# An own buffer for one chunk's turned queries, and the last chunk's weighted sum computed transposed, in a two-layer attention and convolution block

## What was changed

Three things change. Chunk 0's turned queries go to `q_kept[:, 0, :]` instead of `qT`, its 16 transfers are issued four at a time over four rounds of SyncE's loop, after the store of another chunk, and `transpose_q(2)` waits for none of them. The last chunk's weighted sum is computed transposed, token rows of x against exp(k), straight into the two banks of `ps_sT`, and the sum so far is added by a product of `acc` with a diagonal of alpha; the sum of exponentials gets five narrow products of its own (`ps_z`), and the last `accumulate`, two transposes and the diagonal of z go. The value bias, masked by head in SBUF ahead of time, enters as one more product into `ps_mt`. `qs_most` moves from SBUF to PSUM.

```diff
--- before.py
+++ after.py
@@ -98,7 +98,6 @@
         q_sb = work[:, 2 * T:4 * T].rearrange("p (u a d) -> p u a d", u=2, d=DH)
         q_tok = work[:, 2 * T:4 * T].rearrange("p (u t c) -> p u t c", u=2, t=NT)
         qT = work[:, 4 * T:6 * T].rearrange("p (u n) -> p u n", u=2)
-        qT_by_tile = [qT[:, u, :].rearrange("p (j t b) -> p t j b", t=NT, b=SQ) for u in range(2)]
         ws = sb("ws", [P, 2, NH, C], F32R)
         WS = ws[:, :, :, :]
         MThl = ws[:, :, :, :].rearrange("p s h c -> p (s h c)")[:, 0:2 * C].rearrange("p (s c) -> p s c", s=2)
@@ -106,6 +105,7 @@
         xhl = sb("xhl", [P, 2, 2, NH, T], F32R)
         qhl = sb("qhl", [P, 2, 2 * T], F32R)
         q_kept = sb("q_kept", [P, 2, T])
+        q_turned = [q_kept[:, 0, :] if g < PLAIN else qT[:, g % 2, :] for g in range(NCH - 2)]
         qhl_tok = qhl[:, :, :].rearrange("p u (t s c) -> p u t s c", t=NT, s=2)
         xt = sb("xt", [P, 2 * NT * S1C])
         xt_v = xt[:, :].rearrange("p (u t c) -> p u t c", u=2, t=NT)
@@ -143,9 +143,9 @@
         DEVS, D2S = (sm[:, n:n + 2, :] for n in (0, 4))
         pz = bn[:, :, :, :].rearrange("p h c s -> p (h c s)")[:, 0:C]
         spread = pz[:, :].rearrange("p (h c) -> p h c", h=NH)
-        z_diag = gram[:, HID:2 * HID]
+        alpha_diag = gram[:, HID:2 * HID]
         bn_rest = bn[:, :, :, :].rearrange("p h c s -> p (h c s)")[:, C:]
-        qs_last, qs_rows, qs_most = (bn_rest[:, n:n + 1] for n in range(3))
+        qs_last, qs_rows = (bn_rest[:, n:n + 1] for n in range(2))
         qinv = bn_rest[:, NCH:NCH + 2 * NT * HEADS].rearrange("p (u a) -> p u a", u=2)
 
         NADSQ, ADSQ, DEVSQ, MEANX = SVAR, D2, DEV, VAR1
@@ -186,12 +186,12 @@
         ps_q, ps_k = ([ps[:, :, w * HID:(w + 1) * HID] for ps in ps_qk] for w in range(2))
         ps_qT, ps_kmax, ps_krow = PS[:, 4, :], PS[:, 7, 2 * P:3 * P], PS[:, 7, 3 * P:4 * P]
         ps_qT_by_tile = ps_qT.rearrange("p (i t b) -> p t i b", t=NT, b=SQ)
-        ps_S = [PS[:, 4 + (NCH - 1 - g) % 2, 0:S1C] for g in range(NCH - 1)] + [PS[:, 0, 0:S1C]]
-        ps_gram, ps_qs = PS[:, 6, 0:2 * HID], PS[:, 1, 0:1]
-
-        def spilt(u, count):
-
-            return 16 * (P // SQ) * (count + (NT - 1 if u < PLAIN else 0))
+        ps_S = [PS[:, 4 + (NCH - 1 - g) % 2, 0:S1C] for g in range(NCH - 1)]
+        ps_gram, ps_qs, ps_z = PS[:, 6, 0:2 * HID], PS[:, 2, 0:1], PS[:, 3, 0:2]
+
+        def spilt(g):
+
+            return 16 * (P // SQ) * (g // 2 + 1 - (g % 2 < PLAIN))
 
         def by_tile(g, n):
 
@@ -200,8 +200,9 @@
         def tiles(g, n):
             return n if g < PLAIN else n.rearrange("p (t i b) -> p t i b", t=NT, b=SQ)
 
+        ps_qs_most = PS[:, 2, 8:9]
         ring = [PS[:, n, :] for n in (4, 5, 6, 7)]
-        ps_sT, ps_ctx = [PS[:, 3, 0:P], PS[:, 2, 0:P]], PS[:, 7, 0:P]
+        ps_sT, ps_ctx = [PS[:, 0, 0:P], PS[:, 1, 0:P]], PS[:, 7, 0:P]
         ps_mt, ps_gm = PS[:, 5, 0:C], PS[:, 3, 0:C]
         ps_wb = [PS[:, 2, 0:C], PS[:, 3, 0:C]]
         ps_gmean1, ps_dev1, ps_hid, ps_const = PS[:, 0, 0:NH], PS[:, 0, 8:8 + NH], PS[:, 0, 16:17], PS[:, 0, 24:24 + NH]
@@ -214,7 +215,7 @@
         ps_mu = PS[:, 7, 3 * P:4 * P]
         ps_ymean, ps_yvar = PS[:, 4, 64:64 + NH], PS[:, 6, 2 * HID:2 * HID + NH]
         ps_vbias = PS[:, 6, 0:P]
-        ps_gram_last = PS[:, 6, 3 * HID:4 * HID]
+        ps_gram_last = PS[:, 1, 3 * HID:4 * HID]
 
 
         x_in = [sem(f"x_in{n}") for n in range(len(pieces))]
@@ -228,7 +229,7 @@
         xdev_ready, wh_ready, wl_ready = (sem(n) for n in ("xdev_ready", "wh_ready", "wl_ready"))
         nm_ready, spread_ready, vbias_ps, vbias_ready = (
             sem(n) for n in ("nm_ready", "spread_ready", "vbias_ps", "vbias_ready"))
-        krow_ready, zdiag_ready = sem("krow_ready"), sem("zdiag_ready")
+        krow_ready, diag_ready, z_ps, vmask_ready = (sem(n) for n in ("krow_ready", "diag_ready", "z_ps", "vmask_ready"))
         xlog_ready, ylog_ready, ypow_ready, log1_ready = (sem(n) for n in ("xlog_ready", "ylog_ready", "ypow_ready", "log1_ready"))
 
         xt_in = [sem(f"xt_in{u}") for u in range(2)]
@@ -240,7 +241,7 @@
         S_ps, acc_done, q_shift = (sem(n) for n in ("S_ps", "acc_done", "q_shift"))
         q_exp, q_inv, qn_ready, qh_ready, ql_ready = (sem(n) for n in ("q_exp", "q_inv", "qn_ready", "qh_ready", "ql_ready"))
         qT_ps, qT_sb, gram_ps = sem("qT_ps"), sem("qT_sb"), sem("gram_ps")
-        q_st = [sem(f"q_st{u}") for u in range(2)]
+        q_st, q_st_plain = [sem(f"q_st{u}") for u in range(2)], sem("q_st_plain")
 
         sT_ps, sT_act, sT_dve, ctx_ps, ctxm_ready, mt_ps = (
             sem(n) for n in ("sT_ps", "sT_act", "sT_dve", "ctx_ps", "ctxm_ready", "mt_ps"))
@@ -314,14 +315,18 @@
 
             def spill(g):
                 sp.wait_ge(qT_back, g + 1)
+                rows = q_dram[g].rearrange("(j a) (i n) -> i a j n", a=DH, n=P)
                 for i in range(P // SQ):
-                    src = qT[SQ * i:SQ * (i + 1), g % 2, :].rearrange("a (j n) -> a j n", n=P)
-                    if g < PLAIN:
-                        for t in range(NT):
-                            sp.dma_start(q_dram[g].rearrange("(j a) (t i b) -> i t a j b", a=DH, t=NT, b=SQ)[i, t],
-                                         src[:, :, SQ * t:SQ * (t + 1)]).then_inc(q_st[g % 2], 16)
-                    else:
-                        sp.dma_start(q_dram[g].rearrange("(j a) (i n) -> i a j n", a=DH, n=P)[i], src).then_inc(q_st[g % 2], 16)
+                    sp.dma_start(rows[i], q_turned[g][SQ * i:SQ * (i + 1), :].rearrange("a (j n) -> a j n", n=P))\
+                      .then_inc(q_st[g % 2], 16)
+
+            def spill_plain(i):
+                if i == 0:
+                    sp.wait_ge(qT_back, 1)
+                rows = q_dram[0].rearrange("(j a) (t i b) -> i t a j b", a=DH, t=NT, b=SQ)
+                src = q_turned[0][SQ * i:SQ * (i + 1), :].rearrange("a (j t b) -> a j t b", t=NT, b=SQ)
+                for t in range(NT):
+                    sp.dma_start(rows[i, t], src[:, :, t, :]).then_inc(q_st_plain, 16)
 
             def load_queries(n):
                 if n >= 6:
@@ -347,12 +352,15 @@
             sp.dma_start(se_dram, se_w[1][:, 0:J // 2, :]).then_inc(se_bounced, 16)
             for g in range(NCH - 2):
                 load_tokens(g + 2)
-                if g >= 1:
+                if g > PLAIN:
                     spill(g - 1)
-
-
+                if PLAIN <= g < PLAIN + P // SQ:
+                    spill_plain(g - PLAIN)
+
+
+            sp.wait_ge(q_st_plain, 16 * NT * (P // SQ))
             for u in range(2):
-                sp.wait_ge(q_st[u], spilt(u, NCH // 2 - 2))
+                sp.wait_ge(q_st[u], spilt(NCH - 6 + u))
             sp.wait_ge(qk_ps, NCH - 1)
             load_queries(0)
             sp.wait_ge(xl_ready, 2 * NCH - 5)
@@ -367,7 +375,7 @@
             sp.wait_ge(qT_ps, 2)
             load_queries(5)
             for u in range(2):
-                sp.wait_ge(q_st[u], spilt(u, NCH // 2 - 1))
+                sp.wait_ge(q_st[u], spilt(NCH - 4 + u))
             sp.wait_ge(se_bounced, 16)
             for n in range(6, PAIRS - 1):
                 load_queries(n)
@@ -466,6 +474,9 @@
                 low_q(g)
                 if g + 3 < NCH:
                     low(g + 3, 0)
+                if g == NCH - 4:
+                    pool.wait_ge(vbias_ready, 1)
+                    gp.tensor_tensor(vbias[:, :], vbias[:, :], headmask[:, :], ALU.mult).then_inc(vmask_ready, 1)
             scale_q(NCH - 1)
 
 
@@ -587,6 +598,8 @@
 
             def copy_qT(g):
                 act.wait_ge(qT_ps, g - (NCH - 2) + 1)
+                if g == NCH - 2:
+                    act.wait_ge(q_st_plain, 16 * NT * (P // SQ))
                 if g == NCH - 1:
                     ins = sc.activation(q_kept[:, 1, :], ps_qT, ACT.Copy, accum_out=qs_last)
                 else:
@@ -622,9 +635,12 @@
                 rescale(g)
 
             high_q(NCH - 2)
+            act.wait_ge(negmax_ready, NCH)
+            rescale(NCH - 1)
             copy_row(NCH - 1)
             exp_k(NCH - 1)
-            rescale(NCH - 1)
+            act.wait_ge(alpha_ready, NCH)
+            sc.activation(alpha_diag, ident[:, :], ACT.Copy, scale=alpha[:, (NCH - 1) % 2:(NCH - 1) % 2 + 1]).then_inc(diag_ready, 1)
             exp_q(NCH - 1)
             copy_qT(NCH - 2)
 
@@ -633,8 +649,6 @@
                 sc.activation(q_pairs[n][:, :, 0, :], q_raw[n], ACT.Copy).then_inc(mixh_act, 1)
 
 
-            act.wait_ge(acc_done, NCH)
-            sc.activation(z_diag, ident[:, :], ACT.Copy, scale=acc[:, C:C + 1]).then_inc(zdiag_ready, 1)
             act.wait_ge(sT_ps, 1)
             sc.activation(sT[:, 0, :], ps_sT[0], ACT.Copy, scale=RR[:, 0:1]).then_inc(sT_act, 1)
             copy_qT(NCH - 1)
@@ -842,21 +856,32 @@
             product_S(NCH - 2, range(NT - 1, NT))
             gram_matrix(NCH - 2)
             transpose_back(NCH - 2)
-            product_S(NCH - 1)
+            pe.wait_ge(ek_ready, NCH)
```

(49 more changed lines are left out.)

## The program it belongs to

```python
def _L0_conv_ref(x, qkv_w, conv_w, conv_b, gamma, beta):     # linear attention
    qkv = einsum('oc,bchw->bohw', qkv_w, x).reshape(B, 3, HEADS, DIM_HEAD, N)
    q, k, v = qkv[:, 0], qkv[:, 1], qkv[:, 2]
    q = softmax(q, axis=-2) * scale            # over the 32 features of a head
    k = softmax(k, axis=-1)                    # over the N = 128*128 pixels
    v = v / N
    context = einsum('bhdn,bhen->bhde', k, v)
    out = einsum('bhde,bhen->bhdn', context, q)
    y = einsum('oc,bchw->bohw', conv_w, out) + conv_b
    return instance_norm(y) * gamma + beta

def _L1_conv_ref(x, w_conv, w_se1, w_se_out):                # adapted 1x1 convolution
    hid = silu(mean(x) @ w_se1.T)
    w_b = w_conv + (hid @ w_se_out.T).reshape(B, O, C)
    return einsum('bihw,boi->bohw', x, w_b)

x = x + _L0_conv_ref(group_norm(x), ...)       # x: (8, 256, 128, 128) f32, 4 heads of 32
x = x + _L1_conv_ref(group_norm(x), ...)
```

## Where the time went without the edit

| | us |
|---|---|
| time, median of 3 runs (lowest, highest) | 397.5 (396.97, 397.75) |
| time of the profiled execution | 397.85 |
| its span on the slowest core, core 4 | 396.1 |
| spans of cores 0 to 7 | 394.9, 391.2, 394.8, 395.9, 396.1, 395.0, 393.1, 394.9 |
| TensorE busy / VectorE busy / ScalarE busy / GpSimd busy | 332.8 / 309.4 / 243.7 / 244.0 |

### Profiler output for the unedited kernel

One profiled execution on the slowest core, in us unless ns is written; L12 is line 12 of the kernel. 1 busy time (PEld: TensorE's weight loads), 2 busy tenths in 40 slices (PEclk: granted clock), 3 DMA queues, 4 the chain that ended last, 5 costly groups with the idle time before them and its releaser, 6 DMA issues.

```text
span 396.1 us, 5932 instructions; the slowest of 8 cores (391.2 to 396.1 us)
## 1 busy us (share of the span) xinstructions
PE 332.8 (84%) x1999; PEld 291.8 (74%) x1999; DVE 309.4 (78%) x561; ACT 243.7 (62%) x433; POOL 244.0 (62%) x215
## 2 busy tenths in 40 slices
PE   0000069995999999999999998999999999999997
PEld 0000059884999999999999997788887888888885
DVE  3677776956799988988998887778893677777775
ACT  1000425883888889888888864789994344444441
POOL 3000012675899999999999975899993345445451
PEclk9999997996999999999999999999999999999999
DMA  7999969134455545455555449776570345445445
GB/s 201 323 340 346 333 199 242 60 77 127 118 161 159 157 139 135 140 151 161 160 160 142 133 140 263 242 266 227 159 160 2 146 172 213 192 180 213 182 191 212
DMA packets 51630, 72.50 MB, mean 183 GB/s; under 512 B 6288, under 2 KB 37904, under 8 KB 51344
## 3 DMA queue, kind: packets, MB, share of 16 engines
q1 hardware_dynamic: 51600, 72.12, 57.8%
HBM read 47.47 MB, written 25.69 MB: 185 GB/s over the span
## 4 chain that ended last, share of the span: by engine, by line
PE 76%; SPq 12%; DMA 5%; DVE 4%; POOL 1%; issue 1%; ACT 1%; DVEq 1%
PE PS L979 22%; PE PS L763 19%; PE PS L794 13%; PE PS L882 11%; SPq L302 8%; DMA x_sb<-x 4%; PE PS L802 3%; SPq L321 2%; PE PS L717 2%; SPq L306 1%; PE PS L771 1%; PE PS L746 1%; PE PS L956 1%; PE PS L775 1%; DVE bn L1039 1%
## 5 line engine op out<-in xcount | busy, mean ns | idle before, releaser
L763 PE MATMUL PS<-wqk,xhl 128*128 128x256 f32 x744 | 98.8, 288 | 0.0
L763 PEld LDWEIGHTS PS<-wqk,xhl 128*128 128x128 f32 x744 | 92.7, 191 | 0.2 <-issue 0.2
L979 PE MATMUL PS<-xhl,ws 128*128 128x512 f32 (+1 forms) x378 | 84.7, 386 | 0.0
L449 POOL TENSOR_TENSOR xhl<-work,xhl 128x512 fp32r<-128x512 f32 x59 | 76.3, 1293 | 7.3 <-ACT xhl L546 4.9
L979 PEld LDWEIGHTS PS<-xhl,ws 128*128 128x128 f32 x378 | 70.2, 188 | 14.3
L514 POOL TENSOR_TENSOR xhl<-x_sb,xhl 128x512 fp32r<-128x512 f32 x32 | 41.9, 1309 | 49.8 <-ACT xhl L695 45.4
L695 ACT ACTIVATE xhl<-x_sb 128x512 fp32r<-128x512 f32 x62 | 39.0, 632 | 45.1 <-PE PS L979 45.1
L794 PE MATMUL PS<-xt,work 128*128 128x258 f32 x256 | 65.7, 385 | 0.3 <-ACT work L569 0.3
L1239 DVE SCALAR_TENSOR_TENSOR x_sb<-PS,sm,x_sb 128x512 f32<-128x512 f32 (+1 forms) x65 | 46.0, 742 | 20.7 <-PE PS L979 20.6
L546 ACT ACTIVATE xhl<-x_sb,sm 128x512 fp32r<-128x512 f32 x63 | 44.8, 714 | 21.2 <-PE PS L763 11.9
L794 PEld LDWEIGHTS PS<-xt,work 128*128 128x128 f32 x256 | 44.7, 194 | 6.5 <-ACT work L569 0.5
(11 more groups left out here) (223 smaller groups left out, 582.1 us busy)
## 6 DMA issues: line engine op xcount, KB each, us to landing
xt<-x_tok SPq DMA_DIRECT2D x32, 512.0 KB, 4.2
x<-x_sb SPq DMA_DIRECT2D x31, 512.0 KB, 2.6
x_sb<-x SPq DMA_DIRECT2D x12, 1024.0 KB, 21.4
q_dram<-work SPq DMA_DIRECT2D x116, 64.0 KB, 3.0
work<-q_dram SPq DMA_DIRECT2D x8, 512.0 KB, 5.6
xt<-q_dram SPq DMA_DIRECT2D x6, 512.0 KB, 5.8
x_sb<-x SPq DMA_DIRECT2D x5, 512.0 KB, 19.4
work<-se_w SPq DMA_DIRECT2D x4, 512.0 KB, 7.4
```

Of the source, the lines that this page charges most:

```text
L449: gp.tensor_tensor(xhl[:, g % 2, 1, h, :], x_mid[:, h, :], xhl[:, g % 2, 0, h, :].bitcast(F32), ALU.subtract).then_inc(xl_ready, 1)
L763: last = mm(ps_qk[g % 2][:, t, :], xhl[:, g % 2, b, h, t * P:(t + 1) * P], wqk[:, a, h, :], start=(n == 0), stop=(n == len(PARTS) * NH - 1))
L979: last = mm(final(n, o, cols), WS[:, a, h, o * P:(o + 1) * P], parts[:, b, h, cols], start=(h == halves[0] and m == 0), stop=(h == halves[ ...
```

## Expected

TensorE sets the attention stage's pace, 5.31 us a chunk. Core 4 gains 7.6 - 0.7 = 6.9 us with the passage at 0; less 0.3 for another slowest core, 397.5 - 6.6 = 390.9 us, range 388.8 to 393.4.

## Measured

The kernel now needs 1.6% less time.

| | before | after |
|---|---|---|
| time, median of 4 runs each (lowest, highest), us | 397.54 (396.97, 397.75) | 391.01 (390.75, 408.46) |
| ratio, 95% interval | | 0.9839 (0.9822 to 0.9856) |
| slowest core of the profiled execution, its span, us | core 4, 396.1 | core 2, 389.1 |
| spans of cores 0 to 7, us | 391.2 to 396.1 | 388.8, 387.7, 389.1, 388.0, 387.4, 388.6, 386.9, 388.5 |

A forecast was written before the change was run, and what follows sets the result against it.

The forecast's parts named there:

- The size of the wait: Attention stage, core 4: two late projections lose 6.23 + 1.36 = 7.6 us; the change takes this wait away.
- The late landings: SyncE's rounds with four pieces of chunk 0 in the attention stage: 0.7 us left for transfers landing late.
- SyncE's round: Attention stage: one load, four stores and four pieces of chunk 0, nine transfers at 0.64 us, need 5.8 us.
- The slowest core: Whole kernel: other cores lost less, so another may be slowest in the new kernel; 0.3 us more off the gain.
- The passage: After attention: more products against an accumulation, two transposes and a diagonal saved; 0 us, give or take 0.8.
- The narrow TensorE products: Passage: about ten narrow records at 0.15 us each stand ahead of the context, with the bias product.
- The last step of the queries' mean: Passage: 1.31 us for one column while GpSimd works on SBUF; about 1 us less with an operand in PSUM.
- The other side: Stores delayed 1.5 us in each of four rounds, clock 1.5 us more, passage loses 0.8: 398.2 us; chance of slower 0.02.

## Looking back

### Why the prediction was right in its sum, and what in it was off

**The main cause.** The kernel before stored chunk 0's turned queries with 16 transfers out of a buffer that chunk 2 needs again. Issuing them took SyncE 10.3 us, VectorE stood 5.6 us until the last had landed, TensorE stood 5.0 of 10 us behind it, and its next projection ran 4.47 us instead of 3.12, mostly at a granted clock of 0.50. With an own buffer and the transfers issued four at a time, and nothing else changed, the attention stage took 164.7 to 165.8 us on all eight cores where it had taken 169.6 to 172.5, and the cores that kept the full clock spanned 384.8 to 389.5 us, as those of the full change do (385.0 to 389.7), whose time fell from 397.54 to 391.01 us. The rest of the change alone left the wait in place (5.23 us on core 4) and the attention stage at 169.6 to 172.2 us, and its one execution with the full clock on all cores took 397.19 us.

**The size of the wait.** The prediction read from two late projections (11.54 and 6.67 us after the one before, instead of 5.31) a loss of 7.6 us on core 4, and expected all of it back but 0.7 us. Core 4's attention stage went from 172.00 to 164.92 us, 7.1 us less. Right.

**The late landings.** The prediction put 0.7 us aside because four small transfers more in each of four rounds might make the stores land late. The size was about right, the place was not. In those four rounds no turning on core 4 waited, and the steps from chunk to chunk stayed at 5.3 us; of the other cores two had a wait there, of 0.51 and 0.17 us, and their steps grew by 0.1 us at most. Core 4 gave back 0.5 us elsewhere. The step from chunk 23 to chunk 24 took 5.66 us instead of 5.32, and no transfer is in this: on every core of every kernel with the own buffer, and on no core of a kernel without it, VectorE stands 0.42 to 0.44 us there before a small reduction of the keys' maximum, and the trace shows nothing that it waits for. Core 4 after:

```profile
188.78 0.16 DVE L1107 TENSOR_REDUCE shifts<-shifts 128x1 f32<-128x2 f32 x1 [0.44 <-issue]
```

What holds VectorE there stays open. The last step took 0.15 us more than before. There the last turning of the queries waited for the store two chunks earlier, on core 4 for 0.20 us and on core 2 for longer:

```profile
229.58 0.71 DVE L1127 STREAM_TRANSPOSE work<-work 128x512 f32<-128x512 f32 x1 [0.53 <-DMA q_dram<-work]
```

With the rest of the change alone, without the new buffer, that turning waited 0.21 us on core 4 too, so this one is not the new buffer's.

**SyncE's round.** The prediction took 5.8 us for the nine transfers of a round, from the mean of 0.64 us of the burst, which held one pause of 2.89 us. Measured on core 2, the first such round ran from 83.96 to 89.67 us, 5.7 us, with a slower store in it (3.15 us instead of 2.1), and the next from 89.71 to 94.34, 4.6 us. So the pessimistic rate held in one round and was 1.2 us too long in the next.

**Own buffer or spreading.** The prediction did not split the two. The own buffer is not enough: with it and the 16 transfers still in one go, the wait moved to chunk 3 (3.84 us on one core), since the next store stood behind the burst, and the attention stage took 167.5 to 169.9 us instead of 165. Spreading the transfers out of the shared buffer was not run.

**The slowest core.** The prediction took 0.3 us off the gain because other cores had lost less. It was so: the cores' attention stages fell by 4.5 to 7.7 us, the spans lay between 391.2 and 396.1 us before and lie between 386.9 and 389.1 now, and the slowest is core 2, which gained 6.2 us in that stage. That the forecast of 390.9 us met 391.01 so closely is in part luck: core 4's whole span fell by 8.7 us and core 2's by 5.7, since core 4 began the attention stage 1.8 us earlier than in the execution before (65.49 us instead of 67.32) and core 2 0.4 us later (66.91 instead of 66.48), and the sum had no term for that start.

**The passage.** The prediction counted zero, give or take 0.8 us, for the passage between the stages, and the sum of passage and mixing went from 12.39 + 53.21 = 65.60 us to 12.17 + 53.52 = 65.69. Right, but the zero is chance: behind it stand a passage 0.2 us shorter and a mixing stage 0.3 us longer, which nearly cancel, and the prediction had no term for mixing. The narrow TensorE products, which sum the exponentials, were near what was expected: ten records at 0.15 us, 1.5 us, were expected, and they took 0.95 us for eight and 0.36 for two, 1.3 in all. The last step of the queries' mean was expected about 1 us shorter and took 0.16 instead of 1.31 us, but it starts later behind more products, so that it ends 8.97 us after the last turning of the keys' maximum instead of 9.36: 0.4 us earlier, and the start of mixing 0.2. Against this, the context product comes 0.75 us later, ScalarE's copy of the combined matrix 0.69 us later (9.45 us after that turning instead of 8.76), and GpSimd's second subtraction, which prepares the queries for mixing, 0.69 us later (11.13 instead of 10.44). GpSimd then goes through the next subtractions nearly without a gap, TensorE catches up with it at the sixth pair of chunks, and mixing takes 53.5 us instead of 53.2. With the bias product moved behind the context product, in exchange with half of the last Gram product, the subtraction came at 10.66 us and mixing took 53.2 us again: that order, not the transposed sum itself, ate the gain.

**The other side.** The way to no gain was that the small stores delay the others by 1.5 us in each of four rounds and the clock falls again. The clock did not fall: it was granted at 1.00 through the attention stage on all eight cores. A delay was seen, but small: none on core 4, and at most 0.51 us on any core in those rounds (0.93 us on one core with the own buffer and the spread transfers alone).

### What to carry to other kernels

A store with many small pieces costs twice: the buffer is held until the last piece lands, and the queue that issues it holds up whatever stands behind. Give it a buffer that nothing else needs soon, and spread its issues over rounds that have room; the buffer alone left 2.5 to 5 us of the loss. When a chain is shortened on one engine, follow the engines that feed the next stage too: here products put ahead of the context delayed ScalarE and GpSimd by 0.69 us, and mixing took back the 0.2 us that the shorter passage gave.

### What the runs showed of the hardware that I had not expected

The issue of a transfer is not a fixed price. Of 16 transfers of 16 KB, 14 took SyncE 0.43 to 0.54 us, the first 0.62 and the twelfth 2.89, by the chain of waits of the kernel before:

```profile
84.63 0.43 SPq L321
...
85.10 2.89 SPq L321
...
88.03 0.43 SPq L321
...
89.45 1.53 DMA q_dram<-work
```

The last landed 1.53 us after its issue. The Trainium skill, DMA: Bandwidth & Descriptors (Anatomy of one DMA — SWDGE (gpsimd) path), puts the fixed cost of a transfer that GpSimd issues at about 2.0 us, most of it the receipt of the last write; these are issued by SyncE, and the 1.53 us are somewhat less. What the pause of 2.89 us waited for, no run here shows.

One column on VectorE can take 1.3 us. With both tensor operands in SBUF the last step of the queries' mean took 1.31 us in the kernel before and ended at 248.68, as GpSimd's subtraction (246.32 to 248.67) ended. With the own buffer and the spread transfers alone it took 1.32 us on core 7, from 240.26 to 241.58 beside a subtraction from 239.21 to 241.55, and on core 3, where the subtraction stood later beside it (239.73 to 242.07), 1.82 us, from 240.28 to 242.09; that core's passage took 12.87 us instead of 12.38. With one operand in PSUM it took 0.16 us, in the middle of a subtraction (239.28 to 241.63). The subtraction in the kernel before:

```profile
246.32 2.35 POOL L481 TENSOR_TENSOR xhl<-xhl 128x1024 fp32r<-128x1024 f32 x1
```

The Trainium skill, SBUF — State Buffer (SBUF: two separate sides), says that a VectorE instruction with two SBUF inputs and a GpSimd instruction that reads SBUF take a shared port in turn, each for a whole instruction; the four durations agree. The operand was moved together with other parts, so it was not tried by itself.
